# One VectorE instruction instead of four for each pass over a graph row

**Profiler page.** The page is one execution under the profiler, slowest core; times in us unless marked ns, Lnnn a source line. Parts: engine busy times, 40 slices in busy tenths (PEclk is TensorE's granted clock), DMA queues, the critical chain, the costliest instruction groups (busy, mean ns, idle before and its releaser), DMA issues.

```text
span 4539.2 us, 54401 instructions
## 1 busy us (share of the span) xinstructions
PE 2788.8 (61%) x14056; PEld 2078.4 (46%) x14056; DVE 3421.2 (75%) x12471; ACT 1870.7 (41%) x4101; POOL 3228.3 (71%) x3340
## 2 busy tenths in 40 slices
PE   4555667677786466745675456744676366754577
PEld 3444545555554345533454244533455244533455
DVE  5888888877787677767777677767777677777774
ACT  3444445555554234522354234522344234532344
POOL 0777776665577777777777777777777777777774
PEclk9767888888898678957898678966889668976789
DMA  3454544444433333333333333333333333333332
GB/s 81 116 134 131 139 128 114 112 113 106 104 101 107 106 105 106 107 106 106 105 106 108 105 105 106 107 106 105 106 106 108 105 105 106 107 107 109 109 109 67
DMA packets 173875, 490.04 MB, mean 108 GB/s; under 512 B 55117, under 2 KB 62923, under 8 KB 170219
## 3 DMA queue, kind: packets, MB, share of 16 engines
q0 software_dynamic: 159744, 436.42, 33.9%
q1 hardware_dynamic: 13802, 49.92, 4.4%
HBM read 484.42 MB, written 1.70 MB: 107 GB/s over the span
## 4 chain that ended last, share of the span: by engine, by line
POOL 43%; issue 18%; PE 16%; DVE 14%; ACT 5%; DMA 3%; SPq 0%; POOLq 0%; DVEq 0%; ACTq 0%
POOL gath L422 43%; DVE psV L1105 5%; PE psO L562 4%; PE psO L501 4%; PE psS L584 3%; DMA gath<-in_kv_table,rowi 3%; DVE rneg L1143 2%; PE psT L484 2%; ACT short L795 1%; ACT srow L693 1%; PE psT L543 1%; ACT prT L647 1%; DVE topi L974 1%; DVE found L972 1%; DVE part L1033 1%
## 5 line engine op out<-in xcount | busy, mean ns | idle before, releaser
L422 POOL DMA_INDIRECT gath<-in_kv_table,rowi x3328 | 3226.7, 970 | 1262.8 <-issue 992.6
L1105 DVE SCALAR_TENSOR_TENSOR psV<-gath,wmix,psV 128x256 f32<-128x256 f32 x2912 | 1395.8, 479 | 526.6 <-DMA gath<-in_kv_table,rowi 504.5
L562 PE MATMUL psO<-vals,prT 128*128 128x128 f32 x5616 | 950.3, 327 | 958.5 <-ACT prT L647 958.5
L562 PEld LDWEIGHTS psO<-vals,prT 128*128 128x128 f32 x5616 | 862.8, 236 | 1024.0 <-ACT prT L647 914.1
L584 PE MATMUL psS<-keys,qT 128*128 128x512 f32 (+3 forms) x1568 | 849.7, 694 | 239.9 <-ACT keys L647 239.9
L647 ACT ACTIVATE prT<-psT 128x512 f32<-128x512 f32 (+3 forms) x979 | 513.0, 547 | 602.2 <-PE psT L543 419.5
L584 PEld LDWEIGHTS psS<-keys,qT 128*128 128x128 f32 x1568 | 312.5, 227 | 696.4 <-issue 260.8
L647 ACT ACTIVATE srow<-psS 128x512 f32<-128x512 f32 (+2 forms) x628 | 342.7, 553 | 418.9 <-PE psS L584 352.6
L543 PE MATMUL psT<-ident,srow 128*128 128x128 f32 x2256 | 373.5, 299 | 0.0
L734 ACT ACTIVATE fexp<-fin,fneg 128x16 f32<-128x16 f32 x208 | 63.7, 306 | 745.0 <-DVE fneg L1005 744.7
L1143 DVE TENSOR_REDUCE rneg<-srow 128x1 f32<-128x3072 f32 (+25 forms) x162 | 324.4, 2003 | 18.9 <-ACT srow L647 18.8
(11 more groups left out here) (147 smaller groups left out, 4030.8 us busy)
## 6 DMA issues: line engine op xcount, KB each, us to landing
gath<-in_kv_table,rowi POOLq DMA_INDIRECT x3328
srow<-in_adj SPq DMA_DIRECT2D x24, 1455.6 KB, 9.5
srow<-in_adj SPq DMA_DIRECT2D x23, 207.9 KB, 11.1
out_x<-xs SPq DMA_DIRECT2D x25, 64.0 KB
keys<-in_adj SPq DMA_DIRECT2D x1, 1455.6 KB, 14.5
vals<-in_adj SPq DMA_DIRECT2D x1, 1455.6 KB, 20.0
wq_now<-in_Wq SPq DMA_DIRECT2D x8, 64.0 KB, 2.2
wo_now<-in_Wo SPq DMA_DIRECT2D x8, 64.0 KB, 2.0
```

The costliest lines, as they stand in the source:

```text
L422: pool.indirect_dma_start(gath[:, q, k, :], None, kv_table, bass.IndirectOffsetOnAxis(ap=rowi[:, q, k:k + 1], axis=0))\
L562: one = mm(psO[:, 0:D], prT[:, turn_parity(first, i, c), b * P:(b + 1) * P], vals[:, own(first, i), j, :], start=(j == 0), stop=(j == tile ...
L1105: one = v.scalar_tensor_tensor(dst, gath[:, q, k, :], wmix[:, q, k:k + 1], kv_sum, ALU.mult, ALU.add)
```

**Starting point.**

| | before |
|---|---|
| time, median of 3 runs | 4543.12 us (4542.24 to 4546.3) |
| profiled execution | 4541.08 us, span 4539.2 us |
| VectorE busy | 3421.2 us (75%) |
| GpSimd busy | 3228.3 us (71%) |
| TensorE matmul busy | 2788.8 us (61%) |
| ScalarE busy | 1870.7 us (41%) |
| addition on a graph row (L924) | 104 instructions, four in each row |
| sum with maximum (L933) | 104 instructions and 104 accumulator reads |

**Task.**

```python
# graph attention over N = 3327 nodes, D = 128, then product-key attention with 8 heads
Wh = h @ W
Wh1, Wh2 = Wh @ a[:d_out], Wh @ a[d_out:]
e = Wh1 + Wh2.T
e = jnp.where(e > 0, e, ALPHA * e)                  # ALPHA = 0.2
scores = jnp.where(adj > 0, e, NEG_FILL)            # NEG_FILL = -9e15
attention = jax.nn.softmax(scores, axis=1)
h_prime = attention @ Wh
x = x + elu(h_prime)
...
# per token and head: two top-16 searches over 128 keys, 16 best of their sums,
# 16 rows of the key/value tables gathered and mixed by softmax weights, then causal attention
k = jnp.einsum('bnhk,bnhkd->bnhd', kv_scores, keys_table[ind])
v = jnp.einsum('bnhk,bnhkd->bnhd', kv_scores, values_table[ind])
```

**Patch.** The number of pieces goes from four to one. The piece boundaries are computed from it, so both passes become one instruction over 3327 columns; the only sum with maximum waits for the only addition and writes its maximum straight to the row's spare column. `gtop` shrinks to one column and is not used any more.

```diff
--- before.py
+++ after.py
@@ -25,7 +25,7 @@
     AHEAD = 3
     DUO = 2 * NT
     SHORT = NT - 3
-    PIECES = 4
+    PIECES = 1
     PS, H, DK, NK = keysT.shape
     TOP = 16
     GROUP = 4
```

**After the run.** The kernel needs nearly the same time, 0.33% more.

| | before | after |
|---|---|---|
| median of 7 runs each | 4546.19 us (4542.24 to 4547.73) | 4559.91 us (4554.82 to 4563.54) |
| ratio to before, 95% interval | | 1.0033 (1.0021 to 1.0044) |
| span of the profiled execution | 4539.2 us | 4557.4 us |
| VectorE busy | 3421.2 us | 3400.5 us |
| GpSimd busy | 3228.3 us | 3302.9 us |

The account below looks back on a forecast made before the run. The prediction put VectorE on the path in about eight early rows only, with later sections repeating at GpSimd's rate. VectorE's 7 us and a little from GpSimd made 7.5 us saved: 4535.5 us, range 4525 to 4544.

Parts of the forecast that it names:

- VectorE saves 0.85 us per row, 22 us over 26 rows: First section, VectorE's additions and sums with maximum: fewer instructions save 0.85 us per graph row, most of it off the path.
- The 0.07 us taken for the start of an instruction: VectorE's additions and sums: estimated start cost in each instruction, so three additions fewer save 0.2 us.
- Eight rows on the path bring 7 us: VectorE on the path in about eight rows, two ahead of the first section and six in it: 8 x 0.85 = 7 us.
- One gather is held until VectorE first pauses, which comes 1 us earlier: GpSimd's 7.45 us gather lasted until VectorE's pause after its first sum; the pause now follows the addition, about 1 us earlier.
- GpSimd's term: Gathers beside VectorE's passes: the earlier pause adds a little gain, taking the total from 7 to 7.5 us.
- The other side: Gather held to the long sum's end, 2.5 us longer in six rows, 15 us less 2: 4556 us; chance of slower 0.06.
- The shift lasts to the end: After the first section: the time gained should last, as the later sections repeat at GpSimd's rate.

**Why the prediction was wrong.**

**The main cause.** The kernel became slower because VectorE's one long sum with maximum, which reads both operands from SBUF, holds a gather that GpSimd is issuing until the instruction ends. A gather that takes 0.95 us took 3.35 us beside the sum, in every one of the 23 rows that run beside gathers. GpSimd sets the pace of the early rows: from the fourth row to the twelfth, the changed kernel's gathers and the 0.30 us between two of them took 364 of 366 us. With the sum alone in one piece the kernel took 4557.58 us, the whole loss; with the addition alone 4543.01 us, no loss in the median of ten runs. With the same two long instructions reading one operand from PSUM, no gather was held by them and the time was 4519.83 us, 24 us under the kernel before (4543.60 us beside it; that kernel leaves part of the attention scores out, but no gather).

**"VectorE saves 0.85 us per row, 22 us over 26 rows": right.** It saved 0.91 us in the row looked at (8.23 to 7.32 us) and 20.7 us of busy time. The 0.07 us taken for the start of an instruction fits too: one addition took 3.62 us, four 3.83.

**"Eight rows on the path bring 7 us": too much.** At the fifth row the changed kernel was 4.1 us ahead (175.1 against 179.2 us), and only 0.1 us of that was left at the sixth (220.5 against 220.6). With the gathers set free by a PSUM operand, one piece instead of four was worth 2.8 us (4522.62 to 4519.83), or 4.0 us when each is taken against the kernel before timed beside it, not clearly more than nothing. My reading, argued and not shown, is that a shorter VectorE pass gains little in rows that GpSimd paces.

**"One gather is held until VectorE first pauses, which comes 1 us earlier": right for that gather, and the step that failed.** The gather of 7.45 us became one of 6.37. But I stopped at that gather and put what the long sum does to the next one at nothing, so GpSimd's term came out as a small gain where it was the whole loss. The pass behind the pause matters as well: before, the sums were four instructions with a wait between each two, and gathers that started beside them took 0.94 to 1.8 us. After, there is no wait inside the sum, and the next gather is held through all of it, 2.4 us more than its own 0.95. Summed over the gathers of the fourth to the eleventh row (each one's time over 0.95 us, from the timelines), holding cost 35.0 us before and 56.7 after, and the twelfth row began 16 us later.

**"The other side: if the pause doesn't let the gather go on, it is held to the end of the long sum: 4556 us, chance 0.06".** This was close in kind, and in price partly by luck: it was 13 us over the kernel before, and the measured loss is 13.7 us (4546.19 to 4559.91). But its condition did not come about: the pause did let the first gather go, and it is the following one that the sum holds, in 23 rows and not in six. The chance was far too low. The rows at hand spoke for more than 0.06: a gather of 7.45 us beside VectorE's passes says that these passes hold gathers, and the change makes the passes longer.

**"The shift lasts to the end": right, of a shift the other way.** The last graph row was 18.1 us later and the end 18.2 us.

The Trainium skill, "SBUF — State Buffer", section "Who interferes with whom", states that a VectorE instruction with two SBUF inputs contends with a GpSimd instruction that reads SBUF, and that the one that comes second is blocked for the whole of the other. The traces agree: the gather reads its row numbers from SBUF, and it took 3.35 us beside a sum with two SBUF inputs, which had begun before it, and 0.95 us beside the same sum with one. Beside the mask conversion, which has one SBUF operand, the order of the starts did not decide: in the kernel with one piece and a PSUM operand a gather that began 0.18 us before it (299.55 against 299.73 us) was held all the same, to 0.12 us after its end (301.73 against 301.61 us).

The same section of the Trainium skill says that VectorE's `tensor_reduce` never contends on this chip. The trace of the kernel before agrees: a maximum over 2048 columns took 2.27 us from 901.00 us, and the gathers beside it 0.95 us.

So of what the change made longer the operands in SBUF count, and not VectorE's length as such. The mask conversion, which holds gathers too, is the same in both kernels.

What stays open: a long addition holds a gather as the long sum does (a gather of 4.25 us, for one), and yet the kernel with the addition alone in one piece lost nothing in the median. Its one profiled execution, 4554.25 us, did lose: gathers were held for 44.0 us in the fourth to the eleventh row, against 35.0 in the kernel before, and the twelfth row began 11.5 us later. What its shorter executions did instead is not known. One reason why the addition should cost less than the sum can be seen in the kernel before: its four additions follow each other without a wait, and in three of the 23 rows one gather stayed held through several of them (7.45, 5.07 and 7.39 us). Four additions without waits are thus already partly one long instruction to a gather, four sums with waits are not. That this is the whole reason was not tried. How often a gather is caught like this is not fixed by the pieces alone: in the kernel with one piece in all rows but the fourth to the eleventh, which ran those eight rows in four pieces as the kernel before does, it happened in five of the eight and not in three.

**What to carry to other kernels.**

Before a pass is merged into fewer, longer instructions, look at what the other engine does beside it: boundaries between instructions, and waits between them above all, can be where a held neighbour gets through, and those between the sums were worth more here than the start costs that they added. If GpSimd issues gathers beside VectorE, count the instructions with two SBUF operands and their length; moving one operand to PSUM was worth more here than merging them (24 us gained against 14 lost, in a kernel that left part of the scores out). Moving such passes to a time without gathers was not tried. When a trace shows one instruction at eight times its usual length, price that hold for every instruction that will run beside the changed one, not for the one that was seen.

**What the runs showed of the hardware.**

- A gather of 0.95 us that begins after the VectorE instruction that holds it ends 0.82 us after that instruction, for a sum of 3.62 us and an addition of 3.62 us alike.
- The boundary between two VectorE instructions without a wait between them does not always let a gather through: in the kernel before, the mask conversion, four additions and the first sum held one gather for 7.45 us, while in other rows gathers beside such additions took 1.57 us.
- The conversion of the mask, a 1.89 us instruction with one SBUF operand, holds gathers too: 2.18 us where nothing else did, for a gather that had begun 0.18 us before it and ended 0.12 us after it.
